# Weighted sums over gathered rows: from scaled and folded rows to selector matmuls, with a wider eviction in the mode mixing

## The chip, the cores and the metric

The kernel runs on one core of one Trainium2 chip. The metric is the device time of one execution in microseconds, lower being better. Besides TensorE (PE), VectorE (DVE), ScalarE (ACT) and GpSimd (POOL), the core has SyncE (SP), which here only issues transfers. All data is float32.

## The reference, cut to what matters

The input has 64 images of 64 x 64 pixels with 3 channels. A "tower" computes one number for each pixel: a first layer to 32 channels, four Fourier layers, and a small network. The 64 x 64 result of an image is then read as 64 tokens of width 64. An attention layer and a product-key memory layer (called ffn here) follow.

```python
h = x @ Wq_pk; sim = einsum(h, pk_keys)             # two sets of 64 scores per token and head, 8 heads
scores, idx = top_k(sim, 16)                         # in each set
index, score = all 256 sums of pairs; final_scores, pk_idx = top_k(score, 16)
kv_scores = softmax(final_scores); ind = index[pk_idx] + head * 4096
k = einsum('bnhk,bnhkd->bnhd', kv_scores, keys_table[ind])     # weighted sum of 16 gathered rows
v = einsum('bnhk,bnhkd->bnhd', kv_scores, values_table[ind])
out = softmax(causal(q @ k.T)) @ v @ Wo
```

So each of 4096 tokens needs, for each of 8 heads, the weighted sum of 16 rows out of a table of 32768 rows. Keys and values stand side by side, so that a row is 128 floats, 512 bytes.

In a Fourier layer 24 x 12 modes of each image are multiplied by a 32 x 32 complex matrix of their own ("mix"); the inverse transform follows.

## The kernel before, in words

**The tower.** The 64 images go in 8 groups of 8. A group has five stages: four with a Fourier layer and a last one with the small network. One of the first four stages begins with 25 step slots (16 steps of 512 columns, run as a software pipeline with lags of 4 to 9 slots between its parts). Then come the mode phases, in this order: f3, mix, ts, hi and t3. Mix has 6 chunks of 12 modes, ts has 6 banks of results, and both use two PSUM banks for ACT and two for DVE by turns. PE fills a bank, and ACT (even banks) or DVE (odd banks) copies it to SBUF. The copy of a mix bank is four instructions of 32 partitions x 192 elements each (L572, L716, with `mix_dst` and `mix_src`): real and imaginary parts of one operand are stacked over the partitions, so one ts matmul of 96 x 64 then adds both (L437).

**The ffn.** It runs in tiles of 128 tokens, four to a group, and a tile of group g is computed while the tower works on group g+1. A tile has three chains. "Pre": attention and layer norm, query, then the top 16 of two score sets and of 50 candidates (all on DVE), then the "picks" (L1317, L1320, L1322), which turn positions into row numbers. The row numbers are copied to `iu` (L1325), for which POOL waits. "Sums": for each of 8 heads POOL issues 16 indirect transfers (L1084), each fetching for 128 tokens the row of one pick into partitions 0 to 127 of `gb`. ACT multiplies each fetched 128x128 block by the token's weight (L1194, in four parts of four picks, each part waiting for its four transfers), and DVE folds 16 blocks to one by four additions of 1024, 512, 256 and 128 columns (L1338, L1344, L1348). `gb` holds two heads, so that the gathers of head n+2 wait for the last addition of head n. "Post": the attention over 64 tokens, the output product and the last layer norm.

**The order of the work.** A tower group has 178 slots: after each step and at named points of the mode phases every engine calls `slot()` and executes there the ffn events that `timetable()` has put into that slot, in order of their due time. Sums are spread by the table TIME, all else by the table ROOM. The order on each engine is thus fixed: an event that waits holds back the tower's next work on that engine. The last group's ffn has no tower beside it; it is called the tail. All ffn matmuls share one PSUM bank, and before a job PE waits until the previous job's result has been read.

Of the kernel before, what the change touches and what calls it, by code (L numbers as in the profile page):

```python
# [18 lines left out]
U32 = mybir.dt.uint32  # L19
# [12 lines left out]
P = 128  # L32
# [21 lines left out]
CHUNK_MODES = 12  # L54
# [28 lines left out]
def build(nc, c, d, hs, kvd, out):  # L83
# [22 lines left out]
    m2 = dk[:, 0:6 * 8 * 48]  # L106
# [8 lines left out]
    def take(n):  # L115
# [5 lines left out]
                                          take(64))  # L121
# [123 lines left out]
    def _(pe):  # L245
# [13 lines left out]
        def stage(kind, g, st, slot):  # L259
# [173 lines left out]
            for n in range(N_TS):  # L433
                out, full = ring(n, A_TS, B_TS)
                for m in range(4):
                    at = n * 384 + m * 96
                    last = mm(out[0:96, m * 64:(m + 1) * 64], m2[:, at:at + 96], cbd2, start=True, stop=True)  # L437
# [41 lines left out]
    def _(act):  # L479
# [5 lines left out]
        def stage(kind, g, st, slot):  # L485
# [84 lines left out]
            for n, src in even("mix", N_MIX, A_MIX):  # L570
                for part in range(4):
                    done = A(mix_dst(m2, n, part), mix_src(src, part), ACT.Identity)  # L572
                if n == 0:
# [5 lines left out]
                    done = A(m2[0:32, 0:384].rearrange("p (m z) -> p m z", z=48)[:, :, 0], src[0:32, 0:8],  # L579
# [24 lines left out]
    def _(dve):  # L604
# [9 lines left out]
        def stage(kind, g, st, slot):  # L614
# [99 lines left out]
            for n, src in odd("mix", N_MIX, B_MIX):  # L714
                for part in range(4):
                    last = V.tensor_copy(mix_dst(m2, n, part), mix_src(src, part))  # L716
                last.then_inc(s_bD, 1)
# [33 lines left out]
def mix_dst(m2, n, part):  # L751
    pair, k12 = n // 4 * 2 + n % 2, n // 2 % 2
    return m2[32 * part:32 * part + 32, pair * 384:(pair + 1) * 384].rearrange("p (m k r) -> p k r m", m=8, k=24)[
# [3 lines left out]
def mix_src(bank, part):  # L757
    half = part % 2
    return bank[32 * part:32 * part + 32, 0:CHUNK_MODES * 32].rearrange(
        "p (k v r m) -> p v k r m", k=CHUNK_MODES, v=2, r=2)[:, half]  # L760
# [18 lines left out]
def dft_constants():  # L779
# [27 lines left out]
    cbd2 = np.kron(np.kron(np.eye(2), np.ones((2, 1))), np.eye(WIDTH) - 1.0 / WIDTH)  # L807
# [6 lines left out]
def lay_out(a):  # L814
# [17 lines left out]
    for g in range(2):  # L832
# [32 lines left out]
PARTS = 4  # L865
# [5 lines left out]
       + ["pick%d%s" % (n, x) for n in range(3) for x in ("eq", "mul", "sum")])  # L871
JOBS = ["hT", "qkv", "att", "ctx", "res1", "h1T", "qpk", "sim0", "sim1",
        "h1Tq", "qT", "kT", "s0", "s1", "pT0", "o0", "pT1", "o1", "oT", "res2"]
# [10 lines left out]
def tile_events(tile):  # L884
# [33 lines left out]
def timetable():  # L918
# [3 lines left out]
    for at, kind, tile in EVENTS:  # L922
        sums = kind[0:4] in ("fold", "scal") or kind[0:3] == "sum"
# [17 lines left out]

def slot_order(g):


    slots, jobs, count = [[] for _ in range(SLOTS)], 0, 0
    for s, at, kind, tile in TABLE:
        if s // SLOTS == g:
# [476 lines left out]
```

## Time and profile before

| | us |
|---|---|
| median of 3 runs | 6924.59 |
| lowest and highest | 6918.96, 6933.77 |
| the profiled execution's own time | 6917.17 |
| its span | 6915.3 |

| engine | busy us | share of the span |
|---|---|---|
| PE matmuls | 4916.3 | 71% |
| PE weight loads | 3840.7 | 56% |
| DVE | 4543.7 | 66% |
| ACT | 3998.5 | 58% |
| POOL | 4080.6 | 59% |

The busy time of an engine is the time in which at least one of its instructions ran. In a row that groups instructions, the busy time comes first, then the mean of one in ns, and then how long the engine had stood idle right before them, with what ended that idle time. PEclk is the clock granted to TensorE as a share of its full speed of 2.4 GHz; 0.50 is its other level, 1.2 GHz.

### The profile page before, as it was taken

Reading aid. Unit: us, or ns where it says so; the run is one execution under the profiler, and the core shown is the slowest. Engines: PE = TensorE matmul, PEld = TensorE weight load, DVE = VectorE, ACT = ScalarE, POOL = GpSimd, SP = SyncE. Lnnn points to the kernel's source line nnn. Section 1 sums busy time; section 2 is a strip of 40 time slices with the busy share of each in tenths; the row PEclk is TensorE's granted clock in tenths of the full one; section 3 lists DMA queues with packets and bytes.
Section 4 is the critical chain, followed back from the end, with each engine's and each line's share of the span. In section 5 each row is a group of like instructions: output and inputs, shape, how many; then the busy total and the mean of one; then the engine's idle time right before and its main releaser. Section 6 shows DMA issues by size and latency. Waiting matters only on the chain.

```text
span 6915.3 us, 135962 instructions
## 1 busy us (share of the span) xinstructions
PE 4916.3 (71%) x44522; PEld 3840.7 (56%) x44522; DVE 4543.7 (66%) x14790; ACT 3998.5 (58%) x9660; POOL 4080.6 (59%) x4100
## 2 busy tenths in 40 slices
PE   8887778767786877877787778867788677861111
PEld 7864667366663766456663666546664566721111
DVE  5556777577775767576775777667775767764441
ACT  5554566755675656745666556755667456662322
POOL 0002667656674677746675666745776566757775
PEclk9897877867787878867788778867788677885555
DMA  1000222111221122212221222211221112211111
GB/s 40 22 15 28 58 67 64 46 53 56 62 62 42 56 62 61 58 48 57 60 64 41 58 64 60 58 40 55 61 63 55 51 55 60 62 37 51 52 52 42
DMA packets 182081, 362.74 MB, mean 52 GB/s; under 512 B 88000, under 2 KB 90048, under 8 KB 181184
## 3 DMA queue, kind: packets, MB, share of 16 engines
q0 software_dynamic: 131072, 268.70, 14.1%
q1 hardware_dynamic: 50256, 84.79, 3.9%
q8 instruction: 377, 6.18, 0.4%
q14 instruction: 376, 3.08, 0.2%
HBM read 351.10 MB, written 2.10 MB: 51 GB/s over the span
## 4 chain that ended last, share of the span: by engine, by line
PE 33%; DVE 27%; issue 14%; POOL 14%; ACT 11%; DMA 1%; DVEq 1%; ACTq 0%; SPq 0%; POOLq 0%
POOL ffn L1084 14%; PE psum L437 4%; PE psum L312 3%; DVE dk L716 3%; PE psum L425 3%; DVE ffn L1241 3%; PE psum L344 3%; PE psum L296 2%; PE psum L283 2%; ACT ffn L1194 2%; PE psum L447 2%; PE psum L407 2%; PE psum L284 2%; DVE ffn L1344 2%; DVE ffn L1320 2%
## 5 line engine op out<-in xcount | busy, mean ns | idle before, releaser
L1084 POOL DMA_INDIRECT ffn<-in_kv,ffn x4096 | 4080.4, 996 | 2797.9 <-issue 1860.8
L1194 ACT ACTIVATE ffn<-ffn 128x128 f32<-128x128 f32 x4096 | 1300.0, 393 | 823.3 <-DMA ffn<-in_kv,ffn 819.5
L623 DVE TENSOR_REDUCE ssq<-sq 128x16 f32<-128x512 f32 x640 | 437.3, 683 | 467.9 <-ACT yz L497 405.9
L296 PE MATMUL psum<-cst,yz 128*128 128x128 f32 x2560 | 455.5, 306 | 404.0 <-ACT h L504 231.5
L296 PEld LDWEIGHTS psum<-cst,yz 128*128 128x128 f32 x2560 | 322.3, 156 | 694.7 <-issue 404.6
L283 PEld LDWEIGHTS psum<-wconv,h 128*128 128x128 f32 x4096 | 532.2, 201 | 238.4 <-ACT yz L497 165.8
L283 PE MATMUL psum<-wconv,h 128*128 128x128 f32 x4096 | 591.0, 290 | 77.6 <-ACT yz L497 75.0
L494 ACT ACTIVATE sq<-psum 128x512 f32<-128x512 f32 x640 | 379.2, 592 | 420.6 <-PE psum L284 243.0
L312 PE MATMUL psum<-cst,pl 128*128 128x96 f32 x4096 | 578.3, 290 | 1.0 <-DVE pl L662 0.9
L312 PEld LDWEIGHTS psum<-cst,pl 128*128 128x128 f32 x4096 | 549.1, 209 | 5.3 <-issue 3.3
L425 PE MATMUL psum<-xg,wm 32*64 32x32 f32 x18432 | 487.6, 277 | 82.8 <-DVE dk L716 47.4
L284 PE MATMUL psum<-xg,cst 96*128 96x512 f32 x1024 | 543.6, 613 | 0.0
L425 PEld LDWEIGHTS psum<-xg,wm 32*64 32x64 f32 x18432 | 469.1, 204 | 120.6 <-issue 118.6
L1338 DVE TENSOR_TENSOR ffn<-ffn 128x1024 f32<-128x1024 f32 x256 | 313.1, 1223 | 295.1 <-ACT ffn L1194 285.9
L572 ACT ACTIVATE dk<-psum 32x192 f32<-32x192 f32 x768 | 373.3, 486 | 223.2 <-PE psum L425 198.9
L662 DVE COPY pl<-psum 128x512 f32<-128x512 f32 x512 | 351.1, 686 | 222.1 <-PE psum L312 219.0
L716 DVE COPY dk<-psum 32x192 f32<-32x192 f32 x768 | 366.9, 478 | 158.9 <-PE psum L425 122.7
L654 DVE TENSOR_TENSOR yz<-yz,rs 128x512 f32<-128x512 f32 x640 | 437.0, 683 | 4.0
L504 ACT ACTIVATE h<-psum,lnc 128x512 f32<-128x512 f32 x512 | 397.6, 777 | 70.0 <-PE psum L296 66.5
L497 ACT ACTIVATE yz<-psum 128x512 f32<-128x512 f32 x640 | 378.8, 592 | 0.0
L437 PE MATMUL psum<-cst,dk 128*96 128x64 f32 x1536 | 253.7, 368 | 162.7 <-DVE dk L716 132.3
L1176 ACT ACTIVATE ffn<-psum 128x512 f32<-128x512 f32 (+1 forms) x352 | 166.9, 474 | 340.4 <-PE psum L1130 76.7
(145 smaller groups left out, 8923.0 us busy)
## 6 DMA issues: line engine op xcount, KB each, us to landing
wm<-in_modes SPq DMA_DIRECT2D x192, 384.0 KB
ffn<-in_kv,ffn POOLq DMA_INDIRECT x4096
tower<-pl SPq DMA_DIRECT2D x512, 2.0 KB
h<-in_x SPq DMA_DIRECT2D x64, 48.0 KB
ffn<-in_consts SPq DMA_DIRECT2D x1, 1497.0 KB, 8.8
ffn<-tower SPq DMA_DIRECT2D x32, 32.0 KB
out<-ffn SPq DMA_DIRECT2D x32, 32.0 KB, 2.3
cst<-in_consts SPq DMA_DIRECT2D x1, 818.0 KB, 4.4
```

The lines of the kernel that those rows point to most:

```text
L283: mm(y[:, j * P:(j + 1) * P], blk, w, start=(j == 0), stop=False, skip_group_check=True)
L284: last = mm(y, fwi[0:96, (r % 2) * P:(r % 2 + 1) * P], gi[0:96, at:at + BANK], start=False, stop=True, skip_group_check=True)
L296: last = nc.tensor.transpose(t_bank[:, j * P:(j + 1) * P], z[:, j * P:(j + 1) * P], ident)
L312: last = mm(a_bank[at % 2][:, j * 96:(j + 1) * 96], p[:, j * P:(j + 1) * P], fw, start=True, stop=True)
L425: last.append(mm(out, wm[rows, w0:w0 + 64], xs[rows, x0:x0 + 32], start=True, stop=True))
L437: last = mm(out[0:96, m * 64:(m + 1) * 64], m2[:, at:at + 96], cbd2, start=True, stop=True)
L504: A(pixel_run(h, i // 8, i), t_bank.rearrange("p (j x) -> p j x", x=P), fn, scale=lnc[:, 0:1], bias=lnc[:, 1:2]).then_inc(s_h, 1)
L623: V.tensor_reduce(ssq[:, b * 64 + (i % 4) * 16:b * 64 + (i % 4 + 1) * 16], sq[:, (i % 2) * BANK:(i % 2 + 1) * BANK].rearrange("p (a c) -> ...
L654: V.tensor_tensor(z, z, r, ALU.mult).then_inc(s_z, 1)
L716: last = V.tensor_copy(mix_dst(m2, n, part), mix_src(src, part))
L1084: self.nc.gpsimd.indirect_dma_start(out=self.gb[:, at:at + 128], out_offset=None, in_=self.d["kv"], in_offset=bass.IndirectOffsetOnAxis(ap ...
L1194: last = A(row, row, ACT.Identity, scale=self.wt[:, n * TOPK + k:n * TOPK + k + 1])
```

## The change

**Sums.** The 16 transfers of a head are kept, but each now fetches 8 tokens x 16 picks: partition p of transfer c holds pick p mod 16 of token 8c + p/16. For this the row numbers are turned: a new DVE event "spread" writes the numbers of all heads under an 8-fold mask (128x1024), and a new PE job "turn" multiplies it by a 128x16 selector in 8 matmuls; DVE copies its result to `iu`. For each head, DVE multiplies the weights by the mask ("mask", 128x128), PE multiplies by a 128x512 selector ("block"), and ACT copies the bank to `wb`. When all 16 transfers have landed, PE makes the weighted sum ("sum") in 16 matmuls of 128x32 weights by 128 columns, four in a row of each 32-column strip adding up, and ACT copies the result to `kv`. The scales on ACT and the folds on DVE are gone. The wait for the transfers now stands in PE's queue, and POOL's wait for the buffer is ended by ACT.

**Mix.** A mix bank is copied by two instructions of 128 partitions instead of four of 32. The two parts of an operand now stand side by side, so ts takes two matmuls where it took one.

The semaphores of the shared bank are changed to fit. Tables TIME and ROOM stay.

```diff
-                last = mm(out[0:96, m * 64:(m + 1) * 64], m2[:, at:at + 96], cbd2, start=True, stop=True)
+                for half in range(2):
+                    at = half * 384 + m * 96
+                    last = mm(out[0:96, m * 64:(m + 1) * 64], m2[n][:, at:at + 96],
+                              cbd2[:, half * 64:(half + 1) * 64], start=(half == 0), stop=(half == 1))
...
-                for part in range(4):
-                    done = A(mix_dst(m2, n, part), mix_src(src, part), ACT.Identity)
+                for half in range(2):
+                    done = A(mix_dst(m2, n, half), mix_src(src, half), ACT.Identity)
...
+    return bank[:, 0:CHUNK_MODES * 32].rearrange("p (k v r m) -> p v k r m", k=CHUNK_MODES, v=2, r=2)[:, half]
...
-       + ["pick%d%s" % (n, x) for n in range(3) for x in ("eq", "mul", "sum")])
+       + ["pick%d%s" % (n, x) for n in range(3) for x in ("eq", "mul", "sum")] + ["spread", "turn"])
...
-        for p in range(PARTS):
-            events.append((0.13 + (u + (p + 1) / PARTS) / HEADS, "scale%d%d" % (u, p)))
-        events += [(0.15 + (u + 1) / HEADS, "fold%d" % u), (0.16 + (u + 1) / HEADS, "sum%d" % u)]
+        events += [(0.14 + u / HEADS, "mask%d" % u), (0.15 + u / HEADS, "block%d" % u),
+                   (0.15 + (u + 1) / HEADS, "sum%d" % u)]
...
+        elif kind == "turn":
+            pe.wait_ge(self.s_spread, t + 1)
+        elif kind[0:5] == "block":
+            pe.wait_ge(self.s_mask, t * HEADS + int(kind[5]) + 1)
+        elif kind[0:3] == "sum":
+            u = int(kind[3])
+            pe.wait_ge(self.s_gath[u % GB], t * (HEADS // GB * 256) + 256 * (u // GB + 1))
+            self.settled(pe)
+            pe.wait_ge(self.s_block, t * HEADS + u + 1)
...
+        elif kind == "turn":
+            for u in range(HEADS):
+                last = mm(b[:, u * 16:(u + 1) * 16], self.oh[:, u * P:(u + 1) * P], self.eighth, start=True, stop=True)
+        elif kind[0:5] == "block":
+            u = int(kind[5])
+            last = mm(b, self.wmask[:, (u % 2) * P:(u % 2 + 1) * P], self.place, start=True, stop=True)
+        elif kind[0:3] == "sum":
+            u = int(kind[3])
+            for n in range(4):
+                for q in range(4):
+                    at = 4 * q + n
+                    last = mm(b[32 * q:32 * q + 32, 0:P], self.wb[:, (u % 2) * 512 + at * 32:(u % 2) * 512 + at * 32 + 32],
+                              self.gb[:, (u % GB) * 2048 + at * P:(u % GB) * 2048 + (at + 1) * P],
+                              start=(n == 0), stop=(n == 3))
...
-            for k in range(p * TOPK // PARTS, (p + 1) * TOPK // PARTS):
-                row = self.gb[:, (u % GB) * 2048 + k * 128:(u % GB) * 2048 + (k + 1) * 128]
-                last = A(row, row, ACT.Identity, scale=self.wt[:, n * TOPK + k:n * TOPK + k + 1])
-            last.then_inc(self.s_u, 1)
+        elif kind[0:5] == "block":
+            u = int(kind[5])
+            act.wait_ge(self.s_full, f + 1)
+            A(self.wb[:, (u % 2) * 512:(u % 2 + 1) * 512], b, ACT.Identity).then_inc(self.s_block, 1)
+        elif kind[0:3] == "sum":
+            u = int(kind[3])
+            act.wait_ge(self.s_full, f + 1)
+            dst = self.kv[:, (j % 2) * 1024:(j % 2 + 1) * 1024].rearrange("p (w h x) -> p w h x", w=2, h=HEADS)[:, :, u]
+            A(dst, b[:, 0:P].rearrange("p (w x) -> p w x", w=2), ACT.Identity).then_inc(self.s_ws, 1)
...
-            V.tensor_tensor(rows[:, 0:1024], rows[:, 0:1024], rows[:, 1024:2048], ALU.add).then_inc(self.s_add, 1)
...
+        elif kind == "spread":
+            oh = self.oh[:, 0:HEADS * P].rearrange("p (h t k) -> p h t k", h=HEADS, t=8)
...
+            V.tensor_tensor(oh, index, mask, ALU.mult).then_inc(self.s_spread, 1)
+        elif kind == "turn":
+            dve.wait_ge(full, f + 1)
+            V.tensor_copy(self.iu[:, j * 128:(j + 1) * 128].bitcast(U32), b[:, 0:P]).then_inc(self.s_idx, 1)
+        elif kind[0:4] == "mask":
...
+            V.tensor_tensor(dst, row, self.mask8[:, :].rearrange("p (t k) -> p t k", t=8),
+                            ALU.mult).then_inc(self.s_mask, 1)
```

## Rows read from the trace of the kernel before

**Rows 1.** The stretches of the groups (windows view: stretch, length, busy us and count by engine, PEclk).
```profile
15.90:589.80 573.90, 508.07 (x5215) 399.30 (x5215) 303.65 (x716) 311.69 (x573) 0.00 (x0) 0.89 0.06 18
2173.30:2975.90 802.60, 613.67 (x5564) 479.82 (x5564) 566.80 (x1851) 498.46 (x1208) 514.45 (x512) 0.79 0.20 56
6226.00:6880.00 654.00, 96.81 (x343) 74.01 (x343) 237.51 (x972) 192.79 (x622) 497.06 (x512) 0.50 0.19 52
```
**Rows 2.** The chain of waits of the group from 2173.3 to 2975.9, by line.
```profile
by line: issue 14.2%; POOL ffn L1084 8.9%; PE psum L437 4.0%; DVE dk L716 3.8%; DVE ffn L1241 3.3%; PE psum L312 2.6%; ACT ffn L1194 2.5%; PE psum L344 2.4%; PE psum L425 2.1%; PE psum L296 2.1%; DVE ffn L1344 2.1%; PE psum L447 2.0%; DVE y
```
**Rows 3.** Step slots of two stages of that group, then of a stage without ffn (windows).
```profile
2173.30:2291.40 118.10, 81.22 (x467) 72.54 (x467) 90.00 (x319) 60.76 (x147) 53.52 (x55) 0.68 0.15 43
2681.40:2769.70 88.30, 72.28 (x480) 59.23 (x478) 79.37 (x280) 64.98 (x162) 67.88 (x68) 0.92 0.22 64
235.10:298.70 63.60, 60.44 (x442) 50.65 (x440) 41.44 (x98) 37.66 (x71) 0.00 (x0) 1.00 0.06 20
```
**Rows 4.** Waits on POOL and ACT in that group (waits view: total us, times, longest).
```profile
POOL ffn L1084 <- DVE ffn L1325: 95.9, 4, 56.2
...
ACT ffn L1194 <- DMA ffn<-in_kv,ffn: 50.6, 16, 15.3
```
**Rows 5.** The scale and fold instructions, whole execution (groups by line and form).
```profile
L1194 ACT ACTIVATE ffn<-ffn 128x128 f32<-128x128 f32 x4096 | 1300.0, 393 | 823.3 <-DMA ffn<-in_kv,ffn 819.5
L1338 DVE TENSOR_TENSOR ffn<-ffn 128x1024 f32<-128x1024 f32 x256 | 313.1, 1223 | 295.1 <-ACT ffn L1194 285.9 <-DVE ffn L1258 1.1 <-DVE ffn L1239 1.1
L1344 DVE TENSOR_TENSOR ffn<-ffn 128x512 f32<-128x512 f32 x256 | 176.9, 691 | 10.6 <-DVE ffn L1241 1.1
L1348 DVE TENSOR_TENSOR ffn<-ffn 128x128 f32<-128x128 f32 x256 | 76.9, 300 | 8.8
```
**Rows 6.** The copies of the mix banks (groups by line).
```profile
L572 ACT ACTIVATE dk<-psum 32x192 f32<-32x192 f32 x768 | 373.3, 486 | 223.2 <-PE psum L425 198.9 <-issue 16.8
L716 DVE COPY dk<-psum 32x192 f32<-32x192 f32 x768 | 366.9, 478 | 158.9 <-PE psum L425 122.7 <-issue 10.7 <-DVE ffn L1239 8.4
```
**Rows 7.** Mix with ffn and without (windows).
```profile
2298.30:2332.20 33.90, 19.71 (x588) 18.22 (x589) 31.83 (x159) 18.99 (x47) 22.91 (x25) 0.52 0.29 82
305.30:323.70 18.40, 14.63 (x577) 14.02 (x577) 11.49 (x24) 12.13 (x26) 0.00 (x0) 0.61 0.25 69
```
**Rows 8.** ts and hi phases, in pairs (windows).
```profile
2332.20:2340.70 8.50, 7.94 (x48) 7.75 (x48) 3.73 (x28) 2.30 (x7) 6.37 (x8) 0.50 0.21 56
2340.70:2350.30 9.60, 8.61 (x25) 6.76 (x25) 3.73 (x18) 3.43 (x7) 5.62 (x6) 0.67 0.18 48
2801.90:2810.50 8.60, 8.57 (x52) 8.44 (x53) 2.60 (x6) 2.80 (x9) 6.48 (x7) 0.50 0.20 53
2810.50:2817.30 6.80, 5.83 (x27) 4.81 (x25) 2.40 (x3) 4.94 (x12) 5.06 (x6) 0.94 0.18 52
```
**Rows 9.** PE in the timeline: steps, then L356 (start us, length, form, count).
```profile
2403.09 1.08 PE L283 MATMUL psum<-wconv,h 128*128 128x128 f32 x8
2404.01 1.02 PE L284 MATMUL psum<-xg,cst 96*128 96x512 f32 x2
...
2406.71 1.08 PE L283 MATMUL psum<-wconv,h 128*128 128x128 f32 x8
...
550.54 0.62 PE L356 MATMUL psum<-cw,cst 128*32 128x512 f32 x2
550.55 0.62 PE L356 MATMUL psum<-z2x,cst 128*32 128x512 f32 x2
551.00 0.60 PE L356 MATMUL psum<-cw,cst 128*32 128x512 f32 x2
```
**Rows 10.** A small ACT copy out of the shared bank (group by form).
```profile
L1176 ACT ACTIVATE ffn<-psum 64x128 f32<-64x128 f32 x128 | 33.9, 265 | 76.2 <-PE psum L1122 56.0 <-PE psum L1118 17.2 <-PE psum L1110 2.4
```
**Rows 11.** The gathers by mean, in that group and in the tail (groups by line).
```profile
L1084 POOL DMA_INDIRECT ffn<-in_kv,ffn x512 | 514.5, 1005 | 289.2 <-issue 153.5 <-DVE ffn L1325 95.9 <-DVE ffn L1348 39.8
...
L1084 POOL DMA_INDIRECT ffn<-in_kv,ffn x512 | 497.1, 971 | 198.9 <-issue 153.6 <-DVE ffn L1325 43.2 <-DVE ffn L1348 2.1
```

More of the change, by code:

```diff
@@ L714, in stage @@
             for n, src in odd("mix", N_MIX, B_MIX):
-                for part in range(4):
-                    last = V.tensor_copy(mix_dst(m2, n, part), mix_src(src, part))
+                for half in range(2):
+                    last = V.tensor_copy(mix_dst(m2, n, half), mix_src(src, half))
                 last.then_inc(s_bD, 1)
@@ L939, with own_signal @@
 TABLE = timetable()
+def own_signal(kind):
+    return kind in ("turn", "sim0", "sim1") or kind[0:3] == "sum" or kind[0:5] == "block"
 def slot_order(g):
-    slots, jobs, count = [[] for _ in range(SLOTS)], 0, 0
+    slots, jobs, reads, count = [[] for _ in range(SLOTS)], 0, 0, 0
+    before = None
     for s, at, kind, tile in TABLE:
+        if kind in JOBS:
+            free, before = before, (kind, tile)
         if s // SLOTS == g:
-            slots[s % SLOTS].append((kind, tile - TILES * g, jobs))
-            jobs += kind in JOBS
+            off = tile - TILES * g
+            if kind in JOBS:
+                back = None if free is None else (free[0], free[1] - TILES * g)
+                slots[s % SLOTS].append((kind, off, jobs, reads, back))
+                jobs += 1
+                reads += not own_signal(kind)
+            else:
+                slots[s % SLOTS].append((kind, off, None, None, None))
             count += links(kind)
-    return slots, jobs, count
+    return slots, jobs, reads, count
 ORDER_0, ORDER_1, ORDER_G, ORDER_T = slot_order(0), slot_order(1), slot_order(2), slot_order(GROUPS)
@@ L979, in __init__ @@
         self.mask1, self.mask2, self.hoff, self.iota = take(128), take(128), take(128), take(CELLS)
+        self.mask8, self.eighth, self.place = take(128), take(16), take(512)
+        self.wmask, self.wb = mem(2 * 128), mem(2 * 512)
         self.gb = mem(GB * 2048)
@@ L1019, in slots @@
     def slots(self, engine, event, g, order):
-        slots, jobs, count = order
-        first_job, first_link = self.bases(g)
+        first_job, first_read, first_link = self.bases(g)
         self.vbase, self.vn = first_link, 0
-        place = iter(slots)
+        place = iter(order[0])
         def slot():
-            for kind, off, job in next(place):
-                event(engine, TILES * g + off, off % TILES, kind, first_job + job)
-            if event == self.dve_event:
-                self.placed = self.vn
+            for kind, off, job, read, back in next(place):
+                t = TILES * g + off
+                if job is None:
+                    event(engine, t, off % TILES, kind, None, None, None)
+                else:
+                    free = None
+                    if back is not None:
+                        b_kind, b_tile = back[0], TILES * g + back[1]
+                        if b_kind == "turn":
+                            free = (self.s_idx, b_tile + 1)
+                        elif b_kind[0:3] == "sim":
+                            free = (self.s_sims, 2 * b_tile + int(b_kind[3]) + 1)
+                        elif b_kind[0:5] == "block":
+                            free = (self.s_block, b_tile * HEADS + int(b_kind[5]) + 1)
+                        elif b_kind[0:3] == "sum":
+                            free = (self.s_ws, b_tile * HEADS + int(b_kind[3]) + 1 + GB)
+                        else:
+                            free = (self.s_read, first_read + read)
+                    event(engine, t, off % TILES, kind, first_job + job, first_read + read, free)
         return slot
```

104 lines of the change are left out of this document (47 added, 57 removed).

## The prediction

> **What bounds the kernel now.** I read first how the span divides, with the windows over whole groups [rows 1]. The first group has almost no ffn beside its tower and takes 573.9 us; a later one, tower and ffn together, takes 802.6 us, and seven of these follow. Then comes the tail, 654 us from its first gather to its last. So 573.9 + 7 x about 800 + 735 make the span. The tail is POOL's: its 512 gathers have a mean of 971 ns and a gap of 0.30 us behind each (153.6 us behind 504 of them), about 1.27 us each, which fills the stretch [rows 1, 11]. Nothing on PE, ACT or DVE can shorten it. The question is thus what becomes of the 802.6 us, of which 229 are there only because the ffn is.
>
> The chain of waits of that group [rows 2] is owned by nobody. PE lines, DVE lines, ACT lines and POOL relieve each other: POOL has 8.9%, the four costliest PE and DVE lines 2.6 to 4.0% each, the waits without a cause in the profile 14.2%. The windows of the step slots [rows 3] say the same. Without ffn the slots take 63.6 us with PE busy for 60.4 of them, so the tower alone is PE's. With ffn the last of the four stages takes 88.3 us, with DVE busy for 79.4, PE for 72.3 and ACT for 65.0; the first takes 118.1 with DVE at 90.0. DVE is nearest to the bound, PE follows at once, ACT is third. That is the picture to keep in mind, because the change takes work from ACT and DVE and gives work to PE.
>
> POOL needs 32 x 20.4 = 652 us per group; it waits 95.9 us for row numbers (one wait per tile) and ACT waits 50.6 us for gathers [rows 4, 11]. Part of the group goes at POOL's pace whatever the rest does.
>
> **The change, part by part.** All terms are for one group of 802.6 us, and seven are alike.
>
> *Removed: scales and folds.* They keep ACT busy for 162 us a group (1300.0 / 8) and DVE for 84 us (313.1 + 176.9 + 76.9 for three of the folds' four forms, and 0.43 us x 256 = 109 for the one of 256 columns, between its neighbours; by 8) [rows 5]. What matters is the share that stands on the chain: L1194 2.5% = 20 us, L1344 2.1% = 17 us, while L1338 and L1348 are not among the printed lines and so have under 2.0%, 16 us, each; I take 15 and 3 by their busy time [rows 2, 5]. Sum 55 us. The gain is at least nothing, if other waits take their place, and at most 55 us plus their hops. What is late next on ACT is nothing: it falls to some 40 us of 88 in a step stretch. On DVE the picks and searches remain.
>
> *Mix evictions.* Two instructions of 192 columns instead of four: the length of such an instruction goes with its columns, 478 and 486 ns for 32 partitions, and I take the same for 128; were a 128-partition one twice as long, nothing would be gained, which is the lower end. L716 has 3.8% of the chain, 30 us, of which half goes; L572 is not printed, I take 2 us for its half [rows 2, 6]. Together 17 us, mostly where DVE is busy for 31.8 us of a mix of 33.9 [rows 7]. In the group without ffn the mix of 18.4 us is PE's (14.6 busy at a clock of 0.61), and only the first and the last copy are waited for: 2 x 1 us, and 4 x 2.2 = 9 us over its four stages.
>
> Of 55 + 17 = 72 us I count five sixths, 60 us, as won.
>
> *Added: the second ts matmul.* ts is PE's alone: 48 instructions fill 7.94 of 8.5 us, at clock 0.50 in all groups [rows 8], and L437 has 4.0% of the chain. Nothing hides a doubling: 48 more at 0.16 us are 7.7 us. But the clock: hi, right behind, has a mean of 0.67 in one pair and 0.94 in the other, so that it rose after (1 - 0.67) / 0.5 x 9.6 = 6.3 us of hi, and after 0.8 us, that is 14.8 and 9.4 us after ts began. I assume that it rises as late as before. Then the new ts, 16.2 us of work at the lower level, takes 14.8 + 1.4 / 2 = 15.5 us or 9.4 + 6.8 / 2 = 12.8, and hi, wholly at the upper level, 6.6 us. The pairs come to 22.1 against 18.1 and to 19.4 against 15.4: 4.0 us each. So 16 us per group, and 16 us in the group without ffn. Bounds: 2 us (the whole new ts at the upper level) and 7.7 us (no earlier rise for hi) per stage.
>
> *Added: PE's work per head.* "Block" is one matmul of 512 columns; L284, the nearest, takes 1.02 us to its result, and I add 0.2 us for a load of 128 columns that nothing hides. "Sum" is 16 matmuls of 128 columns and 32-wide weights. L283 gives the price one after another: 4 in 0.92 us, 3.7 us for 16. L356 gives the price side by side: four matmuls into four 32-partition strips start within 10 ns, and their second halves 0.46 us later, 0.92 us for 4 x 512 columns; a quarter of the columns, four times, is again 0.92 us and some load, 1.1 us, to which 0.2 us of latency come [rows 9]. I take side by side. Between "sum" and the next "block", which are due at the same moment and share the bank, PE waits for ACT's copy, 0.27 us [rows 10] and 0.2 us for the two signals. Together 1.2 + 1.3 + 0.5 = 3.0 us at the upper clock, 5.0 at the lower, which rules in mix and ts, about a fifth of the group: 32 x (0.8 x 3.0 + 0.2 x 5.0) = 109 us in which PE's tower work stands still.
>
> The Trainium skill, "TensorE: Matmul & The Clock Gate", Part 3 (what overlaps and what doesn't), says that a weight load overlaps running matmuls only when its row group differs. All 16 loads here have the same rows, so by it the strips would lose part of their overlap; the rows of L356, whose four strips have the same rows too, show 10 ns between starts. The rule's full price is the rival "one after another" below.
>
> How much of 109 us is seen? Where PE is the chain, all of it: at 2403 to 2407 one L283 follows the other after 3.62 us with no gap on PE [rows 9], and the last stage, a fifth of the group, alternates between PE and ACT. Where DVE holds the tower up, PE idles anyway (16 of 88.3 us in a step stretch, 37 of 118.1) [rows 3]. Where POOL sets the pace nothing is seen. Bounds: 0 and 109 us. I take one half, 54 us, since PE and ACT hold about as much of the chain as DVE and POOL. ACT's two new copies (0.59 + 0.3 us) and DVE's mask (0.3 us, as L1348) lie inside these 3 us.
>
> *Added: waits.* PE now waits for gathers, where ACT did. It waits once per head, for all 16; what is queued behind is the tower's next step, which waited before too, only by way of ACT. I count no change for this. "Turn" makes PE wait for DVE's "spread" (1.2 us, as L1338) behind picks and tower work, then takes 8 weight loads and a copy: 3 to 6 us later row numbers for each tile, for which POOL waits already, and a hold of PE as long. PE's "block" can wait for "mask" behind DVE's searches in mix. Bounds 0 and 4 x 6 = 24 us; I take 9 us.
>
> *The gathers.* Number and size stay. They are longer in the group (1005 ns) than in the tail (971) [rows 11]; DVE has more to do in the group. The Trainium skill, "SBUF — State Buffer", the part on who blocks whom at the shared port pair, names DVE operations with two SBUF inputs as one cause; the two means agree with that without proving it. Fewer long additions would give back at most 34 ns x 512 = 17 us per group, hidden for the most part, and some 5 us in the tail. There the end gains 1 us (sum in place of four scales and four additions) and the start loses 4 us by "turn": -2 us in all.
>
> **Sum.** Per group -60 + 16 + 54 + 9 = +19 us. Seven groups +133, the first +16 - 9 = +7, the tail -2. The profiled execution took 6917.2 us, so 6917 + 138 = 7055 us; the median of the runs lies 7 us higher: 7062, and I say 7060 us.
>
> **The rivals.**
>
> *PE's work is hidden (faster).* If DVE and ACT are what stretches the group, PE has 189 idle us per group (802.6 - 613.7) to take 109 in. It decides from the share that is seen: with 60 us won and 25 lost elsewhere the group breaks even at 35 / 109, a third. With an eighth seen, all 72 us won and 5 us for the turns, the group is 72 - 16 - 14 - 5 = 37 us shorter: 6924 + 7 - 2 - 259 = 6670 us; with a quarter seen, 60 won and 9 for the turns, 8 us shorter: 6870 us. For it speaks that DVE, not PE, has the highest busy share in the step stretches; against it that the PE waits now stand in the same queue as the tower's matmuls, and that in steps like those of rows 9 PE has no idle time at all. Chance 0.33.
>
> *One after another (slower by much).* If the strips don't overlap, a head costs 2.6 us more at the upper clock and 5.2 at the lower, 32 x 3.1 = 100 us per group, of which, with PE then the bound, two thirds are seen: +67 x 7 = 469, about 7530 us. Chance 0.06.
>
> *It cancels.* The free time falls to POOL's pace and to the row-number waits, and gain and loss meet within 0.2%, 14 us, which is about what a measurement of this kernel can tell from no change: 6925 us, chance 0.05. That the change doesn't do what it says could be so only for the mix copies (128 partitions longer than 32); it would add 14 us a group and is in the range.
>
> **How the numbers follow.** My forecast, slower by PE's work, has 0.56. Its own range comes from a share seen between 0.4 and 0.8 of 109 us (44 to 87) and a gain between 50 and 65 us: 4 to 62 us per group, 6960 to 7370. With the others, the range that leaves out 2 in 10 goes from 6820 (a quarter seen, a little more won) to 7300. Slower by over 0.2%: 0.56 + 0.06 = 0.62; within: 0.05; faster: 0.33.
>
> **What would show it.** In the profile after: L437's group with twice the count, and ts stretches of 13 to 16 us with hi near 6.6; the copies of mix with half the count and the same mean; "sum" matmuls in fours that start together, 1.1 us per head at clock 1; PE busy above 680 us per group and at the top of the chain, DVE near 500, ACT under 370; POOL's wait for row numbers above 96 us per group; the tail unchanged. I am wrong if the step stretches get shorter than 88 to 118 us although PE is busier, or if "sum" takes over 3 us.

## The result, and the profile after

The changed kernel takes 7474 us (7465 to 7484), the kernel before, measured beside it, 6923 us: a ratio of 1.079, with a 95% interval of 1.0775 to 1.0812. The forecast had the sign of the change, but 7060 us is 414 us short, and the range ended at 7300. The profiled execution has a span of 7463.2 us against 6915.3. The difference of 547.9 us lies in the first group (603.8 against 573.9, 30 us), in the six groups from the second to the start of the last (71.8 us each, 431), in the last one up to its tail (78), and in the tail, from its first gather on (9.3).

The windows view of the changed kernel (stretch, length, then busy us and count of PE, PEld, DVE, ACT and POOL, then PEclk, DMA share, GB/s): the first group, the one that answers to the second line of [rows 1], and the tail.
```profile
15.90:619.70 603.80, 542.26 (x5406) 433.70 (x5406) 278.64 (x678) 284.46 (x525) 0.00 (x0) 0.88 0.06 18
2345.20:3225.90 880.70, 728.35 (x6908) 559.29 (x6908) 470.12 (x1710) 354.94 (x712) 498.91 (x512) 0.79 0.19 51
6764.60:7428.20 663.60, 230.48 (x1493) 146.68 (x1491) 166.75 (x879) 63.75 (x180) 498.32 (x512) 0.53 0.20 51
```
ACT lost 144 us and DVE 97 us of work in this group, as meant. PE gained 115 us, and the group is 78 us longer. PE's idle time only went from 189 to 152 us. Now the chain of waits of the same stretch, by line, to be read against [rows 2]:
```profile
by line: issue 8.8%; PE psum L438 7.1%; PE psum L283 5.9%; PE psum L284 5.2%; PE psum L1197 5.1%; PE psum L312 4.7%; PE psum L425 4.4%; PE psum L296 3.3%; PE psum L449 3.2%; PE psum L344 3.1%; PE psum L1203 2.5%; PE psum L407 2.5%; PE psum 
```
No DVE, ACT or POOL line is left among the printed ones. ts (L438) leads with 63 us, "block" (L1197) has 45 and "sum" (L1203) 22. The chain of the whole execution by engine, before and after, says the same:
```profile
PE 33%; DVE 27%; issue 14%; POOL 14%; ACT 11%; DMA 1%; DVEq 1%; ACTq 0%; SPq 0%; POOLq 0%
PE 59%; DVE 16%; issue 9%; POOL 8%; ACT 7%; DMA 0%; DVEq 0%; ACTq 0%; SPq 0%; POOLq 0%
```

The windows of step slots (the first and last of the four stages, to [rows 3]), of a mix (to [rows 7]), and of ts and hi in two stages (to [rows 8]); the last three lines are ts and hi in the second stage of this group, and a ts of the group that starts at 619.7 us:
```profile
2345.20:2472.10 126.90, 93.26 (x619) 79.21 (x619) 82.07 (x306) 46.84 (x91) 58.32 (x61) 0.69 0.16 44
2895.40:2990.60 95.20, 77.97 (x616) 62.45 (x614) 72.08 (x258) 48.61 (x101) 71.55 (x70) 0.95 0.23 62
2480.20:2504.70 24.50, 19.12 (x624) 15.93 (x623) 20.03 (x145) 7.18 (x18) 18.56 (x20) 0.68 0.36 103
2504.70:2520.90 16.20, 15.61 (x97) 15.43 (x97) 3.89 (x27) 1.14 (x3) 11.37 (x12) 0.50 0.20 54
2520.90:2531.50 10.60, 10.11 (x58) 7.66 (x59) 3.61 (x6) 2.71 (x4) 0.31 (x1) 0.74 0.00 0
3025.30:3041.60 16.30, 16.30 (x101) 16.17 (x101) 1.26 (x3) 1.14 (x3) 12.26 (x13) 0.50 0.20 53
3041.60:3049.80 8.20, 7.24 (x26) 5.77 (x25) 2.54 (x4) 3.02 (x4) 2.83 (x3) 0.77 0.13 32
2682.90:2701.80 18.90, 18.38 (x130) 17.31 (x131) 5.72 (x43) 1.42 (x4) 3.65 (x5) 0.53 0.06 18
2701.80:2708.10 6.30, 5.38 (x25) 4.37 (x23) 2.48 (x5) 3.02 (x4) 4.78 (x6) 1.00 0.15 42
1118.40:1128.10 9.70, 9.15 (x97) 9.01 (x96) 1.81 (x7) 1.74 (x4) 4.72 (x5) 0.91 0.16 42
```
The step slots grew by 9 and 7 us, although DVE and ACT have less to do in them. The mix fell from 33.9 to 24.5 us, and over the four stages of the group from 132 to 118. In the two stages of [rows 8] ts doubled and kept the lower clock from end to end, and hi behind it is longer than there, not shorter. It was not so everywhere. Of the 32 ts stretches of the execution 24 have a granted clock of 0.50 and six of 0.53 or 0.54. In the other two the clock rose early in ts: they have 0.91 and 0.93 and took only 9.7 and 9.5 us. The hi of 6.3 us at the upper clock stands behind a ts of 0.53; the sums part alone, with a single ts matmul, has such a hi in the same stage too, so it does not come from the longer ts.

The waits in this group (what waited <- for what: us in total, times, longest), to be read with [rows 4]:
```profile
POOL ffn L1113 <- DVE ffn L1390: 121.0, 4, 57.6
...
POOL ffn L1113 <- ACT ffn L1247: 101.2, 15, 28.6
...
PE psum L1197 <- DVE ffn L1402: 34.2, 11, 10.3
...
PE psum L1197 <- ACT ffn L1247: 19.4, 21, 4.4
...
PE psum L1194 <- DVE ffn L1387: 14.5, 1, 14.5
...
PE psum L1203 <- DMA ffn<-in_kv,ffn: 9.3, 1, 9.3
```
"Block" (L1197) waits for DVE's mask (L1402) for 34.2 us and for ACT's copy (L1247) for 19.4. POOL waits 222 us in total, against 136 before. A timeline of PE, then of DVE in the same microseconds, shows what such a wait is (start, length, form, count, idle before):
```profile
2561.24 0.60 PE L303 MATMUL psum<-cst,h 128*128 128x128 f32 x4
2561.77 1.08 PE L1203 MATMUL psum<-ffn 128*32 128x128 f32 x32
2567.68 2.04 PE L1197 MATMUL psum<-ffn 128*128 128x512 f32 x2 [4.82 <-DVE ffn L1402]
2569.52 1.69 PE L283 MATMUL psum<-wconv,h 128*128 128x128 f32 x8
...
2565.49 0.69 DVE L625 TENSOR_REDUCE ssq<-sq 128x16 f32<-128x512 f32 x1 [0.19 <-DVE rs L649]
2566.09 0.68 DVE L656 TENSOR_TENSOR yz<-yz,rs 128x512 f32<-128x512 f32 x1
2566.69 0.68 DVE L664 COPY pl<-psum 128x512 f32<-128x512 f32 x1
2567.29 0.28 DVE L1402 TENSOR_TENSOR ffn<-ffn 128x128 f32<-128x128 f32 x1
```
All 16 matmuls of "sum" (32 entries) take 1.08 us: the strips do run side by side. "Block" then waits 4.82 us, since DVE has its mask, 0.28 us of work, behind the tower's own instructions. In the eleven waits for the mask together DVE worked 16.5 us on ffn instructions and 11.0 on the tower's; in the longest, of 10.3 us, it was at the searches of "pre". The tower's next matmuls (L283) stand behind "block" in PE's queue. The windows in the wait and right behind it show what the clock did:
```profile
2563.00:2565.00 2.00, 0.00 (x0) 0.00 (x0) 1.76 (x8) 0.20 (x1) 1.39 (x3) 1.00 0.56 189
2567.60:2570.00 2.40, 2.32 (x5) 1.32 (x6) 0.00 (x0) 0.24 (x1) 1.79 (x3) 0.50 0.20 55
```
After the wait "block" takes 2.04 us, where at the upper clock it takes 1.10, and the four L283 take 1.69 us instead of 1.08 [rows 9]. The wait is paid twice: once as time, once at the clock of what follows.

### The profile page after: what moved, and what is told of

Its sections match the earlier page's. It is cut to its first block, busy times and chain, and to the rows that moved or that the text cites. A ratio compares the mean times of both kernels' runs of the same rounds, so it can differ in the third digit from the quotient of the medians.

```text
span 7463.2 us, 153525 instructions
## 1 busy us (share of the span) xinstructions
PE 5837.5 (78%) x55274; PEld 4466.6 (60%) x55274; DVE 3774.9 (51%) x13670; ACT 2835.6 (38%) x5692; POOL 3987.2 (53%) x4100
## 4 chain that ended last, share of the span: by engine, by line
PE 59%; DVE 16%; issue 9%; POOL 8%; ACT 7%; DMA 0%; DVEq 0%; ACTq 0%; SPq 0%; POOLq 0%
POOL ffn L1113 8%; PE psum L438 6%; PE psum L283 6%; PE psum L284 5%; PE psum L425 5%; PE psum L312 5%; PE psum L1197 4%; PE psum L296 3%; PE psum L449 3%; PE psum L344 3%; PE psum L407 2%; PE psum L1203 2%; PE psum L303 2%; PE psum L275 2%; PE psum L336 2%
## 5 line engine op out<-in xcount | busy, mean ns | idle before, releaser
L1113 POOL DMA_INDIRECT ffn<-in_kv,ffn x4096 | 3987.0, 973 | 3440.7 <-issue 1946.0
L1203 PE MATMUL psum<-ffn 128*32 128x128 f32 x8192 | 370.1, 337 | 481.1 <-DMA ffn<-in_kv,ffn 422.5
L1197 PE MATMUL psum<-ffn 128*128 128x512 f32 x512 | 410.0, 894 | 384.1 <-DVE ffn L1402 232.1
L283 PEld LDWEIGHTS psum<-wconv,h 128*128 128x128 f32 x4096 | 543.6, 202 | 225.1 <-issue 122.6
L283 PE MATMUL psum<-wconv,h 128*128 128x128 f32 x4096 | 587.0, 289 | 46.4 <-ACT yz L499 45.8
L1203 PEld LDWEIGHTS psum<-ffn 128*32 128x32 f32 x8192 | 279.5, 134 | 565.2 <-issue 553.2
L425 PEld LDWEIGHTS psum<-xg,wm 32*64 32x64 f32 x18432 | 437.3, 191 | 112.1 <-issue 109.5
L425 PE MATMUL psum<-xg,wm 32*64 32x32 f32 x18432 | 457.6, 266 | 46.3 <-DVE dk L718 16.9
L296 PE MATMUL psum<-cst,yz 128*128 128x128 f32 x2560 | 426.1, 292 | 28.8 <-DVE yz L656 17.8
L1241 ACT ACTIVATE ffn<-psum 128x512 f32<-128x512 f32 x256 | 152.9, 597 | 605.9 <-PE psum L1197 605.9
L1197 PEld LDWEIGHTS psum<-ffn 128*128 128x128 f32 x512 | 103.9, 253 | 464.1 <-issue 464.1
L438 PE MATMUL psum<-cst,dk 128*96 128x64 f32 x2048 | 326.9, 361 | 47.3 <-DVE xg L718 36.9
```

What stands on the lines that cost most here:

```text
L283: mm(y[:, j * P:(j + 1) * P], blk, w, start=(j == 0), stop=False, skip_group_check=True)
L296: last = nc.tensor.transpose(t_bank[:, j * P:(j + 1) * P], z[:, j * P:(j + 1) * P], ident)
L425: last.append(mm(out, wm[rows, w0:w0 + 64], xs[rows, x0:x0 + 32], start=True, stop=True))
L438: last = mm(out[0:96, m * 64:(m + 1) * 64], m2[n][:, at:at + 96], cbd2[:, half * 64:(half + 1) * 64], start=(half == 0), stop=(half == 1))
L1113: self.nc.gpsimd.indirect_dma_start(out=self.gb[:, at:at + 128], out_offset=None, in_=self.d["kv"], in_offset=bass.IndirectOffsetOnAxis(ap ...
L1197: last = mm(b, self.wmask[:, (u % 2) * P:(u % 2 + 1) * P], self.place, start=True, stop=True)
```

## The experiments

Each experiment was timed beside the kernel before, which took 6918 to 6927 us.

**The mix part alone**, with twice the ts matmuls, in the kernel before:
```
-for part in range(4): copy 32 partitions     +for half in range(2): copy 128 partitions
-mm(out, m2[:, at:at + 96], cbd2)             +two mm per mode, halves of cbd2, start/stop
```


> The kernel before with the mix part alone: wide copies of the mix banks and two ts matmuls per operand. Theory 1 (ts is PE's alone, and its clock does not rise earlier, as the trace of the changed kernel shows with 16.2 us per ts stretch): ts grows by 7.7 us in each of 32 stages, mix shrinks by 1 to 4 us, so 32 x (4 to 6.5) = 130 to 210 us slower, 7055 to 7135 us. Rival (my forecast's term: the clock rises as long after the start of ts as before, and hi gives half back): ts near 13 to 15 us, hi near 6.6, and with a mix 4 us shorter no change, 6900 to 6960 us.


Measured 7000 us, 1.0113 (1.0096 to 1.013). The windows of its mix and its ts in the stage of [rows 7] and [rows 8]:
```profile
2341.30:2369.50 28.20, 19.67 (x588) 18.14 (x588) 24.55 (x149) 10.99 (x35) 21.50 (x23) 0.52 0.34 94
2369.50:2385.70 16.20, 15.62 (x96) 15.44 (x96) 3.60 (x27) 2.31 (x7) 12.24 (x14) 0.50 0.21 54
```
Over the four stages of the group mix fell from 132 to 108 us and ts rose from 35 to 66, with hi unchanged (32 and 33). The part is a loss by itself, all of it from ts. The time lies between the two ranges: below theory 1, because mix won 6 us per stage and not 1 to 4, and above the rival.

**The sums part alone** in the kernel before (mix and ts as they were):
```
-ACT: scales of all 16 rows per head     -DVE: "fold" (128x1024 to 128x128 by additions)
+DVE: "spread", "mask"     +PE: "turn", "block", "sum"     +ACT: copies of weights and sums
```


> The kernel before with the sums part alone: selector matmuls for the weighted sums, mix and ts as before. Theory 1 (the two parts add up): the changed kernel's 7474 less what the mix part costs alone, 7265 to 7345 us. Rival (the sums cost everything and the longer ts is hidden behind POOL): 7420 to 7474 us. Rival (the sums alone are near neutral, as forecast): below 7060 us.


Measured 7403 us, 1.0703 (1.0685 to 1.0721). The two parts' losses, 83 and 485 us, make 568; the change cost 551. They add up within about 3%. The 7403 us lie between the ranges of the first two theories; that the sums alone are near neutral is refuted.

**What the removal is worth**: the kernel before with one scale of 8 columns per four rows, and three of the four folds cut to 8 columns (the last one, of 128 columns, stays); most of the weighted sums is left out.
```
-for k in all 4 picks: A(row, row, scale=wt[k])   +for the last k: A(row[:, 0:8], row[:, 0:8], ...)
-rows[:, 0:n] + rows[:, n:2 * n]                  +rows[:, 0:8] + rows[:, n:n + 8]
```


> The kernel before with the scales and folds cut down to almost nothing: one scale of 8 columns per part instead of four of 128, three additions of 8 columns and the last of 128; all waits and events stay; the weighted sum is left out. It prices what the removal alone can win. Theory A (the removed work was on the path, and PE's new work is seen almost in full): 55 to 70 us per group, 7 groups, 6430 to 6540 us. Rival B (picks, searches and POOL take over at once, the removal wins little): 0 to 20 us per group, 6780 to 6920 us.


Measured 6652 us, 0.9619 (0.9603 to 0.9635). Its group (windows view, the columns of above):
```profile
2098.40:2863.30 764.90, 606.44 (x5564) 475.75 (x5564) 508.64 (x1850) 378.39 (x824) 500.02 (x512) 0.80 0.22 59
```
120 us of ACT and 58 us of DVE work less make the group 38 us shorter, more than rival B allows and less than theory A. So all that the sums part adds costs the step from 6652 to 7403, 751 us, or 107 us for each of seven groups. That is PE's new work and waits, and with them whatever the later row numbers and the later release of the buffer cost.

**Only the scales removed**, folds kept whole:


> The kernel before with only ACT's scales cut down (one of 8 columns per part), DVE's folds whole; the weights are left out of the sums. The cut of both won 266 us. Theory A (ACT's 134 us per group were what cost): 180 to 240 us less than before, 6680 to 6740 us. Rival (DVE's folds were, since DVE is busiest in the step stretches): 0 to 90 us less, 6830 to 6920 us.


Measured 6839 us, 0.9889 (0.9869 to 0.9908), as the rival has it. The scales are worth 81 us and the folds, cut after them, the other 187: the work taken from DVE, not that taken from ACT, carried most of the gain. The other order was not run.

**One ts matmul in the changed kernel**; the second half of each mode's sum is left out.
```
-for half in range(2): mm(..., start=(half == 0), stop=(half == 1))   +one mm, start=True, stop=True
```


> The changed kernel with the second ts matmul of each operand left out, so that the imaginary part's product is missing from the result; the wide copies of mix stay. It prices the doubled ts alone. Theory 1 (ts runs at the lower clock from end to end and nothing hides it): 32 x 7.7 = 246 us less than the changed kernel, 7228 us, with ts at 8.5 us and hi as before. Rival (my forecast: the clock rises a fixed time after ts begins, so that a short ts is followed by a slow hi): hi grows by 2 us per stage when ts shrinks, 130 us less, 7340 us.


Measured 7206 us, 1.0398 (1.0379 to 1.0417), 268 less than the change, near theory 1. Over eight groups that is 33 us per group. Against the sums part alone it differs by the copies of mix, which are thus worth 197 us, 25 per group.

**"Block" twice**, the same matmul issued two times:
```
+for _ in range(2):
     last = mm(b, wmask[...], place, start=True, stop=True)
```


> The changed kernel with each block matmul issued twice, same result. That is 0.85 us more of PE per head at the upper clock and 1.7 at the lower, some 38 us per group and no new wait. Theory B (PE's ffn work is paid one to one in the seven groups, nothing in the tail): 7474 + 7 x 38 = 7740 us. Rival (half of it is seen, as my forecast took): 7600 us. Rival (hidden): below 7510 us.


Measured 7527 us, 1.0888 (1.0867 to 1.0908): 53 us more than the change, although 64 more matmul entries per group took 39 us more in this line (89.2 against 49.9). The windows row of its group has the reason, and behind it stands the line of the doubled matmul in the groups by line:
```profile
2366.50:3247.00 880.50, 728.08 (x6972) 542.08 (x6972) 469.52 (x1710) 354.02 (x712) 497.87 (x512) 0.83 0.19 51
```
```profile
L1198 PE MATMUL psum<-ffn 128*128 128x512 f32 x128 | 89.2, 835 | 53.8 <-DVE ffn L1403 34.3 <-ACT ffn L1248 19.5
```
PE's busy time is that of the change to 0.3 us, with PEclk 0.83 instead of 0.79: the rest of PE's work got shorter by what was added. The 53 us are nearest to the rival "hidden", and far from theory B. Extra work on PE at this place, with no new wait, is cheap. What then costs 107 us?

**The mask earlier.** DVE gets each mask one head ahead of its "block"; nothing else is moved.
```
-(0.14 + u / HEADS, "mask%d" % u)     +(max(0.14 + (u - 1) / HEADS, 0.07), "mask%d" % u)
```


> The changed kernel with every mask due one head earlier, blocks where they are. It parts the gain of 305 us, which masks and blocks moved together gave, in two: PE's wait for DVE's mask (34 us per group) and its wait for ACT's copy between a sum and the next block (19 us per group). Theory D (DVE, which stands behind its searches and picks when PE asks for the mask, is the cost): 200 to 240 us less than the changed kernel, 7235 to 7275 us. Rival (the hand-over between sum and block, 32 times a group, is): 60 to 110 us less, 7365 to 7415 us.


Measured 7248 us (7201 to 7306), 1.0468 (1.0415 to 1.0522): 226 us less than the change. Its group, then the waits of "block" and of POOL in it:
```profile
2273.60:3115.90 842.30, 704.52 (x6908) 542.77 (x6908) 469.56 (x1709) 354.56 (x712) 503.69 (x512) 0.82 0.20 54
```
```profile
POOL ffn L1113 <- DVE ffn L1390: 93.7, 4, 57.0
POOL ffn L1113 <- ACT ffn L1247: 85.5, 12, 26.4
...
PE psum L1197 <- ACT ffn L1247: 30.7, 31, 9.9
```
The wait for the mask has left the printed waits, but "block" now waits 30.7 us for ACT's copy instead of 19.4: in front of "block" PE waits 22.9 us less. The group is 38.4 us shorter. 23.8 of them are busy time, as the same 6908 matmul entries ran at a higher clock, and 14.6 are idle time of PE. POOL waits 43 us less. Theory D holds; of all the versions this one has the widest spread of times.

**"Block" moved as well.** Masks as above, and "block" early enough not to stand right behind the "sum" before it.
```
-(0.15 + u / HEADS, "block%d" % u)     +(0.10 + u / HEADS, "block%d" % u)
```


> The changed kernel with every mask due one head earlier and every block due at 0.10 + u/8 instead of 0.15 + u/8, so that a block no longer follows a sum in one slot. In the changed kernel PE waits 53 us per group between sum and block, 34 for the mask and 19 for ACT's copy. Theory W (PE's waits cost as much as its work): 350 us less than the changed kernel, about 7110 us. Theory B (what costs is only the time in which PE works on the ffn; its waits fall where it would wait anyway): 7400 to 7475 us.


Measured 7170 us, 1.0356 (1.0338 to 1.0375), 305 less than the change. Against the masks alone that is 79 us less, with about 40 us of doubt from the spread of that run. The wait for ACT's copy of the "sum" (30.7 us per group there) has left the printed waits, so I put the gain down to this hand-over; that it is the hand-over alone is not shown, since "block" also stands elsewhere now. The time lies 60 us above theory W.

**No "block" on PE.** In the sums part alone, the weights of a whole tile are turned once ("wturn", 8 small matmuls per tile), and DVE multiplies them out per head (128x512) where PE ran "block".
```
-block: mm(b, wmask[u], place)     +wturn: 8 mm per tile; mask: V.tensor_tensor(wb[u], wT[u], place, mult)
```


> The sums part alone, with the block matmul per head replaced: the weights of all eight heads are turned by one PE job per tile (8 matmuls of 16 columns), and DVE multiplies them with a 128x512 selector for each head, 0.69 us. PE keeps only the sum per head. Against the kernel with the sums part alone, PE loses a hold of about 1.6 us for the block and up to 1.7 us of waiting in front of it, 103 us per group, and gains 4 x 3; DVE gains 17 us. Theory A (what holds PE is seen in full): 75 to 90 us per group less than the sums part alone, 6650 to 6800 us, faster than before. Rival (half is seen): 35 to 45 us less, 6950 to 7100 us.


Measured 7111 us, 1.0283 (1.0265 to 1.03): 292 us less than the sums part, for 32 matmuls and their two waits less per group, with 17 us more DVE work. It is what the rival asked, half seen, and not theory A. With both turns placed later, so that PE would wait less for DVE's products:


> The sums part alone with the weights turned once per tile, and now each turn due later than the DVE work that it waits for: the turn of the row numbers by 0.025 of a tile, that of the weights by 0.035 to 0.04. There PE waited 25 us per group for the row numbers and 15 for the weights. Theory W (PE's waits are paid like its work): 7 x 30 = 210 us less than without the shift, 6900 us, level with the kernel before. Rival (POOL gets its row numbers later by as much and the gain goes there): 7050 to 7110 us.


Measured 7091 us, 1.0236 (1.0214 to 1.0258). That is 20 us less, 3 per group, and the rival holds. Two of the waits of PE that the shift was to remove, as they were without it (L1197 is "turn", L1200 "wturn"):
```profile
PE psum L1197 <- DVE ffn L1389: 18.7, 1, 18.7
PE psum L1200 <- DVE ffn L1423: 15.0, 3, 6.7
```
With a third (6.1 us) PE waited 39.8 us per group for DVE in front of the turns, and 1.9 us with the shift. So 38 us of waits went and next to nothing came of it. PE waited elsewhere instead (its idle time in this group is 153 us against 155), and POOL, which needs the row numbers of a "turn", waits for them 118.4 us per group in place of 112.4.

**The copies of mix in another way.** In the kernel before, each mode takes 8 matmuls of 32 weight columns instead of 4 of 64, so that a bank is copied by two instructions of 64 partitions, and ts keeps one matmul:
```
-for k in (0, 2, 1, 3): mm(out[64 rows], wm[rows, w0:w0 + 64], xs)
+for k, r in (0, 0) ... (3, 1): mm(out[32 rows], wm[rows, w0 + 32 * r:w0 + 32 * r + 32], xs)
```


> The kernel before with the mix result laid out otherwise: real parts in partitions 0 to 63 and imaginary parts in 64 to 127, by eight matmuls of 32 weight columns per mode instead of four of 64. Two copies of 64 partitions then do for a bank, and ts keeps its single matmul. In the kernel with the mix part alone the mix stretches fell by 23 us per group and by 5 us in the first one. Theory 1 (the copies bound mix, PE's smaller matmuls run side by side): 7 x 23 + 5 = 166 us less than before, 6750 us. Rival (PE pays for twice the number of matmuls, 1.3 us per chunk): 6950 to 7050 us.


Measured 7106 us, 1.027 (1.0252 to 1.0288). Groups by line in its steady group:
```profile
L426 PE MATMUL psum<-xg,wm 32*32 32x32 f32 x4608 | 69.9, 232 | 47.5 <-issue 43.2 <-DVE xg L715 3.0
```
In the kernel before, PE stood idle for 10.1 us in front of 2304 such entries; here 47.5 us in front of 4608, 43.2 of them "issue". The limit seems to have become the number of instructions, and the mix grew to 148 us per group. That is dearer than even the rival had it.

And with the copies cut from four to three only, PE's work untouched:
```
-for part in range(4): copy 32 partitions
+copy 128 partitions (the half of parts 0 and 2); wait for it; copy parts 1 and 3 again, 32 partitions each
```


> The kernel before, with the banks of mix copied by three instructions instead of four: one over all 128 partitions that takes the half which parts 0 and 2 need, then parts 1 and 3 over 32 partitions with the other half, behind a wait of the engine for its own wide copy. ts stays as it was, one matmul per mode. Theory (the length of such a copy goes with its columns, and mix with ffn is held by its copies): going from four to two won 23 us per group of mix (132 to 109 us), thus 11 for going from four to three, less 24 x 2 waits per group, of which half are seen, 24 x 0.15 = 4 us: 7 us less per group, 6923 - 8 x 7 = 6870 us, between 6840 and 6900. Rival (the wait for the engine's own write costs as much as the copy saves, 0.4 us and more): 6923 us or more, and mix stays at 132 us per group.


Measured 6854 us (6848 to 6868), 0.9904 (0.989 to 0.9919). This is the version that beats both kernels. Its mix in the stage of [rows 7]:
```profile
2277.10:2308.40 31.30, 19.56 (x589) 17.95 (x589) 29.07 (x153) 16.15 (x41) 21.64 (x23) 0.53 0.32 87
```
31.3 us against 33.9, PE's time unchanged; over the four stages 122 against 132 us, so that about 11 of the 24 us that the mix part alone won in mix are had without touching ts, as its theory has it.

## Why the prediction was wrong

The forecast per group was -60 + 16 + 54 + 9 = +19 us. The runs give -63 + 33 + 107 = +77, with 72 to 78 measured. These prices are the steps of one row of kernels (before; scales and folds cut; sums alone; changed with one ts matmul; changed), so their sum must come near the measured loss and does not test them. Each holds in this order.

*What was won (60 forecast, 63 measured): right in sum by luck, since two misses of opposite sign nearly cancel.* Scales and folds gave 38 us, where five sixths of 55 are 46. The 20 us that the chain's share of L1194 put on the scales were too many: they gave 81 us in all, 12 per group. The mix copies gave 25 us where 14 were forecast; the 128-partition copy has the length of the 32-partition one (513 and 481 ns against 486 and 478), as assumed. Groups by line, whole execution:
```profile
L574 ACT ACTIVATE dk<-psum 128x192 f32<-128x192 f32 x256 | 105.8, 513 | 269.5 <-PE psum L425 241.7 <-issue 27.8
L718 DVE COPY dk<-psum 128x192 f32<-128x192 f32 x256 | 103.8, 481 | 275.6 <-PE psum L425 261.0 <-issue 10.9 <-DVE ffn L1347 1.1
```

*ts (16 forecast, 33 measured): a failed step.* It is "I assume that it rises as late as before", a fixed time after ts began. In 30 of 32 stretches the doubled ts has a clock of 0.50 to 0.54, and hi, 36 us over the four stages of the group, is as long as with one ts matmul (36). The bound of 7.7 us per stage, "no earlier rise for hi", is what happened there: 32.3 us over the four stages of the group. In the two stretches with 0.91 and 0.93 the clock rose in ts's first microseconds, and ts took 9.7 and 9.5 us, where before it had taken 9.5 in both. The runs do not show why ts stays at the lower clock in most stages while PE is busy for 15.6 of 16.2 us, nor what is different in those two. They show that twice as many matmuls did not raise it by themselves.

*The waits (9 forecast for "turn" and "mask"): the costliest failed step.* The prediction said that PE's "block" can wait for "mask" behind DVE's searches in mix, and gave this no price of its own. The wait was 34.2 us per group. None of its eleven parts lies in mix, and DVE was then at the tower's own work as well as at ffn instructions. Moving the masks alone gave back 226 us, 32 per group.

*PE's work (54 forecast, 75 measured for all that is left of the sums part): a term that was too small.* The prices at the upper clock were right: "sum" 1.08 us (1.1 forecast before latency), "block" 1.10 (1.2), the copy between them 0.5. But by the timeline 15 of 32 blocks, not a fifth, ran at the lower clock (mean 872 ns per entry, two entries to a matmul). Groups by line of the steady group:
```profile
L1197 PE MATMUL psum<-ffn 128*128 128x512 f32 x64 | 49.9, 872 | 53.6 <-DVE ffn L1402 34.2 <-ACT ffn L1247 19.4
L1203 PE MATMUL psum<-ffn 128*32 128x128 f32 x1024 | 44.2, 326 | 17.6 <-DMA ffn<-in_kv,ffn 9.3 <-DVE ffn L1416 3.7 <-DVE ffn L1408 3.4
```
These two lines and the waits ahead of them hold PE for 165 us, "turn" for another 30. Of the 107 us that the sums part adds per group, 32 go with the mask's wait; the other 75 stand against 54 + 9. No run parts these 75 us further, into PE's holds and what POOL loses by later row numbers and buffers (its waits are 222 us per group against 136). "I take one half" was the wrong kind of answer, since the share differs by kind. 22.9 us of waiting less in front of "block" came with a group 38.4 us shorter, because the clock rose too. But 38 us of waits in front of the turns were worth 3 us, as other waits took their place. "Block" a second time was paid with 53 / 7 = 8 of 39 us. Taking "block", its copy and its mask out of PE's queue gave 292 / 7 = 42 us for 49.9 + 53.6 = 103 us in which they held PE, net of "wturn" and of DVE's products.

So of the 58 us per group that separate +19 from +77, 23 belong to the mask's wait, counted as the whole of the 9 us, 17 to ts, 21 to PE's other work (75 less 54) and 8 to scales and folds, while the copies gave back 11. The first group was forecast at +7 us and grew by 30: ts took 16 us per stage less 8.5, four times, its mixes gave back 5, and 5.5 us more passed before its first mix, which the prediction did not have; why is open.

*The rivals.* "One after another" named a time, about 7530 us, that is near the measured one, by a mechanism that did not happen. The Trainium skill, "TensorE: Matmul & The Clock Gate", Part 3, has weight loads overlap running matmuls only where the row group differs. The measurement differs from it: here 16 matmuls with loads on the same rows took 1.08 us, side by side, as L356 had shown [rows 9]. "PE's work is hidden" fell: PE had 189 idle us and took in little, because its idle time is made up of waits for the other engines; 152 us were still idle after, with 115 us more work. *The gathers* came to a mean of 974 ns from 1005 [rows 11], and it bought nothing, since POOL waited longer. With only the scales cut the mean is 1002, with the folds cut too 977, so in the group it goes with the folds. But in the tail of the kernel before, where as many folds run beside as many gathers, it is 971, and 973 in the changed kernel without folds: the folds alone do not make the gathers longer. *The tail* was forecast at -2 us and grew by 9.3: between its gathers the gaps put down to "issue" rose from 153.6 to 164.5 us, for a reason that is open.

## What to carry to other kernels

In a kernel whose engines take turns, price new work on the engine that the others follow by kind, waits and plain work apart, and do not count its idle time as room for either until you know what ends it. A wait in its queue can cost more than its length, because everything behind it waits too and the clock may fall. Taking it away can also win nothing, when another wait takes its place. When an operation moves to such an engine, make its inputs due on the producer a step earlier, and let no two jobs that share a buffer stand next to each other. Before a removal is bought with more instructions elsewhere, look for the version that keeps the other engine's work as it is: here three copies for four won 72 us (1%), two copies for four with doubled ts matmuls lost 83.

## What the runs showed of the hardware

The granted clock of PE answered to what PE did in both directions. After a wait of 4.82 us a matmul of 512 columns took 2.04 us, after one of 1.88 us at 2903 us of the same execution 1.10:
```profile
2900.26 1.08 PE L1203 MATMUL psum<-ffn 128*32 128x128 f32 x32
2903.22 1.10 PE L1197 MATMUL psum<-ffn 128*128 128x512 f32 x2 [1.88 <-DVE ffn L1402]
```
Issuing "block" twice raised the group's granted clock from 0.79 to 0.83, so that the added 39 us left PE's busy time where it was. "The default state is throttled, and activity releases the throttle", says the Trainium skill, "TensorE: Matmul & The Clock Gate", Part 1; both rows agree with it, while most ts stretches stayed at 0.50 although PE was busy for 15.6 of 16.2 us. And 32x32 matmuls seem to have come to a limit of their own: twice the number of entries of half the weight columns took 69.9 us of PE in place of 62.4, but 43 us of idle "issue" beside it.
